# One token tower on one core: the first blocks' weights behind the last norm, the second list in step 8, the last masks ahead of the first list's marks

**Profiler page.** One profiled execution on the slowest core, in us unless ns is written; L12 is line 12 of the kernel. 1 busy time (PEld: TensorE's weight loads), 2 busy tenths in 40 slices (PEclk: granted clock), 3 DMA queues, 4 the chain that ended last, 5 costly groups with the idle time before them and its releaser, 6 DMA issues.

```text
span 605.1 us, 11868 instructions
## 1 busy us (share of the span) xinstructions
PE 519.0 (86%) x3482; PEld 314.0 (52%) x3483; DVE 428.1 (71%) x927; ACT 336.8 (56%) x790; POOL 226.6 (37%) x282
## 2 busy tenths in 40 slices
PE   0558899995999999999997997459979999999991
PEld 0224223532334333444243333048979999999991
DVE  3579998894888999898679989984675344334420
ACT  1224676773788798788987877125342234423430
POOL 6892230423360233201422420022455565665542
PEclk9979999996999999999999999679998999999996
DMA  4282151129130338321313559287222333233321
GB/s 117 61 122 54 34 83 17 37 55 127 47 68 21 63 66 101 49 67 28 80 34 90 93 79 295 69 264 233 41 47 39 56 50 59 46 52 54 44 28 20
DMA packets 42252, 45.24 MB, mean 75 GB/s; under 512 B 10419, under 2 KB 37045, under 8 KB 42198
## 3 DMA queue, kind: packets, MB, share of 16 engines
q0 software_dynamic: 12864, 19.97, 19.4%
q1 hardware_dynamic: 29334, 24.62, 18.6%
HBM read 17.88 MB, written 7.70 MB: 42 GB/s over the span
## 4 chain that ended last, share of the span: by engine, by line
PE 61%; DVE 19%; issue 6%; POOL 5%; DMA 4%; ACT 3%; DVEq 1%; SPq 1%; POOLq 0%; ACTq 0%
PE psum L1390 11%; PE psum L1531 11%; PE psum L1508 8%; DVE MX L1188 6%; PE psum L1451 5%; PE psum L1458 5%; PE psum L1443 4%; PE psum L1515 4%; DVE arena L1202 3%; PE psum L1480 3%; POOL H L667 3%; PE psum L1427 2%; PE psum L1415 2%; ACT arena L825 2%; DMA arena<-MRM 1%
## 5 line engine op out<-in xcount | busy, mean ns | idle before, releaser
L825 ACT ACTIVATE arena<-psum 128x512 f32<-128x512 f32 x384 | 205.4, 616 | 50.5 <-PE psum L1451 28.2
L1188 DVE TENSOR_REDUCE MX<-psum 128x1 f32<-128x512 f32 x192 | 123.1, 680 | 21.2 <-PE psum L1443 20.6
L1202 DVE SCALAR_TENSOR_TENSOR arena<-arena 128x1024 f32<-128x1024 f32 x96 | 117.0, 1239 | 10.3 <-ACT arena L825 10.1
L1390 PE MATMUL psum<-arena 128*17 128x512 f32 x768 | 103.4, 611 | 11.9 <-DVE arena L1202 9.4
L732 POOL DMA_INDIRECT result<-T,slot_dest x39 | 65.4, 1677 | 65.7 <-DVE T L1318 64.5
L572 POOL DMA_DIRECT2D KS<-arena x72 | 36.9, 514 | 118.8 <-ACT arena L806 55.0
L1458 PE MATMUL psum<-KS,QS 96*128 96x512 bf16 x192 | 65.9, 385 | 1.1 <-ACT arena L825 0.9
L711 POOL DMA_INDIRECT xg_sb<-x_rows,slot_token x39 | 40.0, 1025 | 67.2 <-DVE slot_token L1123 38.1
L858 ACT ACTIVATE arena<-psum,b_sb 128x128 f32<-128x128 f32 x120 | 32.2, 397 | 55.5 <-PE psum L1515 55.5
L1443 PE MATMUL psum<-late_stacks,arena 96*128 96x512 bf16 x144 | 52.2, 403 | 8.9 <-DMA late_stacks<-arena 7.5
L1451 PE MATMUL psum<-arena,late_stacks 98*128 98x512 bf16 x144 | 52.6, 387 | 8.0 <-DMA arena<-MRM 6.5
(11 more groups left out here) (221 smaller groups left out, 743.8 us busy)
## 6 DMA issues: line engine op xcount, KB each, us to landing
late_stacks<-arena POOLq DMA_DIRECT2D x72, 64.0 KB, 3.7
QS<-arena SPq DMA_DIRECT2D x72, 64.0 KB, 3.6
KS<-arena POOLq DMA_DIRECT2D x72, 64.0 KB, 3.5
arena<-w SPq DMA_DIRECT2D x8, 576.0 KB, 9.6
arena<-arena SPq DMA_DIRECT2D x54, 64.0 KB, 3.8
arena<-w SPq DMA_DIRECT2D x8, 384.0 KB, 7.5
x_rows<-X SPq DMA_DIRECT2D x4, 384.0 KB, 4.0
result<-H SPq DMA_DIRECT2D x4, 384.0 KB, 4.6
```

Of the source, the lines that this page charges most:

```text
L825: act.activation((P1, P2)[ps][:, n % PRING, :], s, ACT.Exp, scale=(QSCALE, SIM_SCALE)[ps]).then_inc(done, 1)
L1188: dve.tensor_reduce(MX[:, g % 2, CT * i + c:CT * i + c + 1], slot(k), AX_X, ALU.max).then_inc(freed[k % RING], 1)
L1202: dve.scalar_tensor_tensor(p, p, 1.0, p, ALU.is_ge, ALU.mult).then_inc(masked, 1)
L1390: last = pe.matmul(acc[ps][32 * i:32 * i + VW, :], V[b][:, c, GH * (g % GB) + i, :], (P1, P2)[ps][:, n % PRING, :], start=c == 0, stop=c = ...
```

**Timings so far.**

- median of 3 runs: 608.1 us (606.5 to 609.6)
- profiled execution: its own time, its span: 606.86 us, 605.1 us
- TensorE busy, of the span: 519.0 us, 86%
- VectorE: 428.1 us, 71%
- ScalarE: 336.8 us, 56%
- GpSimd: 226.6 us, 37%
- mean granted TensorE clock: 0.958 of full

**Task.**

```python
h = tok(ids)                                   # 8 hashed table rows per token, layer norm
h = h + attention(layernorm(h))                # 12 heads of 16; softmax, then a second pass
h = h + moe(layernorm(h))                      # below
# attention's second pass: out -> proj -> unit tokens; sim = 10 * u @ u.T, sim < 0 -> -inf,
# softmax(sim) @ v -> proj
# moe: 8 experts, 192 -> 768 -> 192, each token goes to its 2 best experts
probs = softmax(x @ gate_w.T);  top_w, top_i = top_k(probs, 2);  top_w = top_w / (sum(top_w) + 1e-9)
final[token] += top_w * (gelu(x @ w1[e] + b1[e]) @ w2[e] + b2[e])
```

**Change tried.** Five edits, none of which adds or removes arithmetic. (1) The last two masks, and with them TensorE's last `pv` and ScalarE's `save`, stand ahead of mark, tag and rows of the first list; `normalise` stands between rows0 and rows1, the last `o_transpose` ahead of the list's matmuls. (2) Of `stage` only block 0's copy stays ahead of the last norm; `share` goes behind its `apply`, block 1's copy behind that, and `weigh` behind block 2's copy. (3) `list_late`, `read_late` and `finish_late` go from step 6 to step 8, and `late_read` is waited for at block 9 in place of block 7. (4) GpSimd's gathers 4 to 7 no longer wait for the store of H; the first scatter does. (5) Gather 16, which waits for the second list, stands behind scatter 8 in place of ahead of it.

```diff
-                    (14, "finish"), (14.2, "stage"), (14.3, "share"), (14.4, "weigh")):
+                    (14, "finish"), (14.2, "stage"), (19, "share")):
...
     ('route',): (
-        1088, 1092, 1106, 1117, 1118, 1120, 1125, 1129, 1131, 1132, 1134, 1135, 1136, 1137, 1139, 1140, 1141, 1148),
+        1088, 1092, 1106, 1117, 1118, 1129, 1130, 1131, 1133, 1134, 1137, 1138, 1139, 1140, 1141, 1146, 1149),
...
                 pool.wait_ge(lists_ready, 1)
-                pool.wait_ge(h_stored, 16 * B)
-                pool.wait_ge(dump_in, 32)
                 for j in range(XRING, AHEAD):
                     gather(j)
                 for j in range(NBLK):
+                    if j + AHEAD < NBLK and j + AHEAD != EARLY:
+                        gather(j + AHEAD)
+                    if j == 0:
+                        pool.wait_ge(h_stored, 16 * B)
+                        pool.wait_ge(dump_in, 32)
+                    pool.wait_ge(y_weighted, j + 1)
+                    pool.indirect_dma_start(out, ...)
                     if j + AHEAD == EARLY:
                         pool.wait_ge(tokens_ready, 2)
                         pool.wait_ge(lists_ready, 2)
                         pool.wait_ge(x2_stored, 32 * B)
-                    if j + AHEAD < NBLK:
                         gather(j + AHEAD)
-                    pool.wait_ge(y_weighted, j + 1)
-                    pool.indirect_dma_start(out, ...)
...
                             stage(0, 0)
-                            stage(1, 1)
...
-                    elif j0 == 6:
+                    elif j0 == 8:
                         finish_late()
...
-                    if isinstance(j0, int) and j0 == 6:
+                    if isinstance(j0, int) and j0 == 8:
                         read_late()
...
+                stage(1, 1)
                 take_tokens(1, 1)
                 stage(2, 0)
+                for i in range(3):
+                    weight_tags(wtag[:, :, :, i, :], 0, i).then_inc(wtags_ready, 1)
...
-                    if isinstance(j, int) and j == 7:
+                    if isinstance(j, int) and j == 9:
                         pe.wait_ge(late_read, 1)
...
                 def list_late():
+                    pe.wait_ge(y_biased, 8)
                     pe.wait_ge(late_tagged, 5)
...
-                    if isinstance(j0, int) and j0 == 6:
+                    if isinstance(j0, int) and j0 == 8:
                         list_late()
```

More of the change, by code:

```diff
@@ L260 @@
         856, 874, 886, 907, 920, 935, 949, 961, 970, 981, 993, 1002, 1011, 1023, 1032, 1040, 1048, 1068, 1077, 1084,
[1 row of a table removed]
[1 row of a table added]
     ('save', 1): (
-        465, 571, 656, 737, 818, 877, 944, 980, 1017, 1059, 1101, 1138),
+        465, 571, 656, 737, 818, 877, 944, 980, 1017, 1059, 1101, 1128),
     ('normalise', 1): (
-        499, 584, 670, 765, 839, 895, 950, 997, 1029, 1104, 1115, 1133),
+        499, 584, 670, 765, 839, 895, 950, 997, 1029, 1104, 1115, 1132),
     ('o_transpose', 1): (
-        676, 698, 905, 908, 1036, 1039, 1142, 1143),
+        676, 698, 905, 908, 1036, 1039, 1135, 1136),
     ('proj_out',): (
-        707, 714, 912, 914, 1045, 1047, 1144, 1145),
+        707, 714, 912, 914, 1045, 1047, 1142, 1143),
     ('out_norm', 'stats'): (
-        717, 926, 1054, 1146),
+        717, 926, 1054, 1144),
     ('out_norm', 'moments'): (
-        729, 931, 1055, 1147),
+        729, 931, 1055, 1145),
     ('out_norm', 'rstd'): (
-        735, 932, 1062, 1149),
+        735, 932, 1062, 1147),
     ('out_norm', 'apply'): (
-        741, 939, 1073, 1150),
+        741, 939, 1073, 1148),
     ('gate_transpose',): (
@@ L724, in _ @@
                 for j in range(NBLK):
+                    if j + AHEAD < NBLK and j + AHEAD != EARLY:
[4 more added lines that the diff above has]
+                    pool.wait_ge(y_weighted, j + 1)
+                    pool.indirect_dma_start(out, bass.IndirectOffsetOnAxis(ap=slot_dest[:, j:j + 1], axis=0), Y[j % 2], None,
+                                            compute_op=ALU.add).then_inc(scattered[j % 2], 16)
                     if j + AHEAD == EARLY:
@@ L728, in _ @@
                         pool.wait_ge(x2_stored, 32 * B)
-                    if j + AHEAD < NBLK:
                         gather(j + AHEAD)
-                    pool.wait_ge(y_weighted, j + 1)
-                    pool.indirect_dma_start(out, bass.IndirectOffsetOnAxis(ap=slot_dest[:, j:j + 1], axis=0), Y[j % 2], None,
-                                            compute_op=ALU.add).then_inc(scattered[j % 2], 16)
             @block.scalar
@@ L1109, in _ @@
                             stage(0, 0)
-                            stage(1, 1)
                         elif part == "share":
                             share(0)
-                        elif part == "weigh":
-                            for i in range(3):
-                                weight_tags(wtag[:, :, :, i, :], 0, i).then_inc(wtags_ready, 1)
                         elif part == "take":
```

**Estimate beforehand.** TensorE was taken to bound the kernel (61% of the chain, VectorE 19%), standing idle for VectorE in places. 0.8 us ahead of the loop plus 3.4 in it make 4.2: median 608.1 to 603.9, 8-in-10 range 600.8 to 606.9.

**Outcome.** Change in run time: -0.73%.

The changed kernel takes 603.53 us (median of 7 runs, 601.26 to 605.36), the kernel before 607.38 beside it (7 runs, 605.43 to 609.67): a ratio of 0.9927 with a 95% interval of 0.9899 to 0.9955, so 0.7% faster. The profiled execution of after took 604.22 us with a span of 602.5 and a mean granted clock of 0.951 (before 606.86, 605.1, 0.958).

What follows compares the result with a forecast made beforehand.

Steps and rivals of the forecast that it cites:

- The masks first: Ahead of the loop: masks run from 387.21 to 389.57; first list 1.40 us later, w2's load 1.49 us earlier.
- Stage, share and weigh out of the way: Ahead of block 0: H is added at 400.7 in place of 403.75, 3.05 us earlier on VectorE.
- What is late next: the first gather: Block 0's transposes wait for a gather landing in 6.8 us; 0.8 us remain at block 1's first layer.
- (a): Gather before block 0 lands in 2.7 us and is hidden; VectorE bounds the stretch: 601.7 us; chance 16%.
- (b): Gather before block 0 is the bound and slower, landing in 8.7 us: 605.8 us; chance 13%.
- (d): Slower: gather 0 gets through only when w2 has landed, first layer 8.3 us late: 613.0 us; chance 5%.
- The clock, which I left at nothing: TensorE's clock in the first layers of blocks 0 and 1: no effect, bounds 2 us gained or lost.
- a low clock past block 1's first layer: Sign of being wrong: TensorE's clock still at its lower level after block 1's first layer.
- the 0.8 us: Gain ahead of the loop: block 1's first layer at 412.0 against 412.85 us before.
- The second list in step 8: In the block loop: step 8's transposes start 3.4 us earlier, with bounds of 2.7 and 4.2.
- (c): Block 9 stops TensorE in step 8; the loop's gain shrinks to about 1 us: 606.3 us; chance 15%.
- Gathers and scatters at nothing: Edits to gathers 4 to 7 and gather 16 cost nothing; without cover each costs one landing, 2.7 us.

Runs made afterwards that it cites:

- both with the tags split: The change, and the change without edit 1, each with two of three share tags of the second list moved from step 4 to 6: 0.9898 and 0.9878.
- both with w2 later too: The change and the change without edit 1, both with tags split and w2's last five DMAs held until gather 1 landed: 0.9888 and 0.9912.
- the fastest kernel: The change without edit 1, with two of the three share tags of the second list moved from step 4 to step 6: 600.14 us, ratio 0.9878.
- the kernel with w2 later: The change with w2's last five DMAs held until gather 1 landed, w2 awaited ahead of block 0's output layer: 602.66 us, ratio 0.9921.

**Why the prediction was right, step by step.**

**The masks first**: right in every row. `normalise` at 392.21 (predicted 392.34), VectorE idle until it is there, `finish` at 396.95 (397.0), w2 at 393.33 (393.46). What the prediction did not draw from its own terms: they make the list 1.4 us later, the first gather waits for the list, and block 0 for the gather, so that by them edit 1 alone costs 1.4 us there. (Two slips in the working change nothing: the one-hots end at 396.72 by its terms, not 396.76, and with 2.40 and 0.5 the lower bound of the loop's term is 2.5, not 2.7.)

**Stage, share and weigh out of the way**: the addition to H starts at 400.65 (400.7). But that the projection is done by 399.9 and does not bind failed: it took 5.46 us at the lower clock, and the second half of H waited 1.19 us for it. The gather, later still, hid that.

**What is late next: the first gather**: right. Block 0 starts at 404.69 (404.67), 6.87 us behind the gather's issue, and the layers at 405.87 (405.95) and 412.16 (412.05). The Trainium skill's fit ("DMA: Bandwidth & Descriptors", Anatomy of one DMA; 2.3 us for this gather, an estimate) does not agree; with part of w2 held back it was 4.9 us, so the load beside it is part of the difference. Rivals (a), (b) and (d) are out.

**The clock, which I left at nothing**: this step failed, inside its bounds of 2 us. I had the layers of blocks 0 and 1 in view. The loss came one layer later, a low clock past block 1's first layer, which the prediction had named as a sign of being wrong: step 0's first layer took 1.45 us more (4.37 against 2.92) and turned the 0.8 us into a loss of 0.76 at step 0's transposes. In time the part ahead of the loop cannot be told from nothing (1.0002, an interval of about 1.1 us to either side), and edit 1 by itself costs 3.8 us, of which the expectation of that run had 1.4.

**The second list in step 8**: right. 3.54 us in the trace, 3.6 alone in time, predicted 3.4: the wait for block 5's share was 1.20 us (1.4), the list's matmuls 1.87 (1.7), `read_late` stopped nobody (0.3). Rival (c) did not come.

**Gathers and scatters at nothing**: right for the change (0.9930 without edit 4). Without edit 1 the cover is gone: in the kernel with edit 2 alone, gather 4's wait for the store of H cost about half of what edit 2 had won by then in its trace.

**The sum**: 4.2 us predicted; the medians differ by 3.85, the two profiled executions by 2.64. The total fits mainly because its larger term was right; of the smaller one the trace shows nothing at the end and the runs cannot tell it from nothing. That the term that failed was the small one is luck.

What is not settled: why the clock falls again at step 0. In the profiles the layer there ran at the lower level in seven of the eight kernels with edit 1, and in none of the six without it (the kernel before among them), each in one execution. That edit 1 alone loses 3.8 us is measured; that the clock takes 1.5 of them is read from the trace. The mean granted clock of all runs, and not of the profiled ones alone, goes the same way: in each of the four pairs of kernels that differ by edit 1 only, its median is lower with the edit: 0.945 beside 0.952 (edit 1 alone, before), 0.952 beside 0.957 (the change, without edit 1), 0.954 beside 0.958 (both with the tags split), 0.952 beside 0.958 (both with w2 later too). What in the order of the work makes it fall was not found. The projection's level does not go by edit 1 alone: it was at the lower one, wholly or for most of the 16 matmuls, in all eight kernels with the edit, and in three of the six without it, as in edits 3 and 5 alone and in the fastest kernel:

```profile
397.62 5.22 PE L1481 MATMUL psum<-PW,OT 97*128 97x192 f32 x16 [0.77 <-ACT OT L838]
```

```profile
397.00 4.87 PE L1483 MATMUL psum<-PW,OT 97*128 97x192 f32 x16 [0.77 <-ACT OT L839]
```

**What to carry to other kernels.**

A piece taken off the path by moving it is worth what the next wait leaves of it: name that wait (here a share behind tags, a gather under a weight load, biases behind that load) and look whether it, too, can be moved; splitting the tags gave some 0.3% in each of two kernels, though their intervals overlap. Follow a gain ahead of a loop to the first steady step: the granted clock can take it back several instructions after the stretch that was changed. Before a time of one profile is set against that of another, look where the two stand ahead of the edits: here 0.88 us of an apparent gain was there already. And try each part of a bundle alone, since here one of five edits does harm by itself (0.6%) that the bundle covered.

**What the hardware showed.**

The same 16 matmuls of the projection took from 2.85 to 5.46 us, and the same 24 of step 0's first layer 2.92 to 4.54, with the level of the clock. In the change the level fell the second time, at 417.26 us, with TensorE idle for no more than 0.61 us ahead of that layer and at work from 412.16 on. It does not follow from the instructions alone: the change and the kernel with w2 later are alike up to 393 us and 0.3 us apart, and yet their windows of 383.5 to 386.5 us read (the change first):

```profile
383.50:386.50 3.00, 1.91 (x9) 0.15 (x8) 2.62 (x12) 0.83 (x2) 0.00 (x0) 0.50 0.01 3
```

```profile
383.50:386.50 3.00, 0.84 (x8) 0.00 (x0) 2.62 (x12) 0.56 (x2) 0.00 (x0) 1.00 0.01 3
```

This fits what the Trainium skill states ("TensorE: Matmul & The Clock Gate", Part 1): what the gate counts is not reset when a kernel starts, and so the point of change varies from run to run.
